# Epsilon as a 33rd column of the squares, in a decoder layer on one core

**Profiler page.** The page is one execution under the profiler, slowest core; times in us unless marked ns, Lnnn a source line. Parts: engine busy times, 40 slices in busy tenths (PEclk is TensorE's granted clock), DMA queues, the critical chain, the costliest instruction groups (busy, mean ns, idle before and its releaser), DMA issues.

```text
span 964.6 us, 19636 instructions
## 1 busy us (share of the span) xinstructions
PE 892.6 (93%) x7569; PEld 509.4 (53%) x7569; DVE 675.8 (70%) x1313; ACT 448.9 (47%) x748; POOL 482.8 (50%) x558
## 2 busy tenths in 40 slices
PE   1788999999999999999999898899999999999996
PEld 1455666666666666666666554444444444444442
DVE  6887888778887888778887749665554554445962
ACT  3645655666566665666566634222323333232210
POOL 1658877788778877788772420110620010004833
PEclk9988999999999999999999999999999999999998
DMA  7613000000000000000022026222462244236683
GB/s 271 191 55 139 5 20 17 21 3 18 16 18 13 8 18 16 18 3 18 16 69 91 12 69 259 88 88 88 118 188 88 93 169 130 87 114 202 195 258 103
DMA packets 42415, 81.90 MB, mean 85 GB/s; under 512 B 11778, under 2 KB 12098, under 8 KB 42370
## 3 DMA queue, kind: packets, MB, share of 16 engines
q1 hardware_dynamic: 37378, 66.58, 20.9%
q0 software_dynamic: 4992, 14.70, 5.3%
HBM read 67.62 MB, written 13.65 MB: 84 GB/s over the span
## 4 chain that ended last, share of the span: by engine, by line
PE 52%; POOL 24%; DVE 11%; issue 7%; ACT 3%; DMA 1%; POOLq 1%; SPq 0%; DVEq 0%; ACTq 0%
PE ps L1184 15%; PE ps L1186 15%; PE ps L1185 15%; POOL hrs L664 9%; POOL pr L724 4%; PE ps L1190 3%; POOL rstd L652 2%; POOL dk L680 1%; PE ps L1356 1%; POOL kraw L706 1%; POOL pr L726 1%; POOL od L698 1%; POOL vx L712 1%; POOL x_all L717 1%; POOL gate L692 1%
## 5 line engine op out<-in xcount | busy, mean ns | idle before, releaser
L1157 ACT ACTIVATE big<-ps 128x512 f32<-128x512 f32 x64 | 38.2, 597 | 226.4 <-PE ps L1186 226.4
L664 POOL TENSOR_TENSOR hrs<-hve,neg_half 128x16 f32<-128x16 f32 x43 | 133.4, 3103 | 3.4
L2218 DVE TENSOR_SCALAR big<-big 128x512 f16<-128x512 f32 x64 | 27.9, 435 | 109.2 <-ACT big L1157 105.9
L1184 PE MATMUL ps<-big,w1h 128*128 128x512 f16 x256 | 97.1, 379 | 0.8 <-DVE big L1695 0.8
L1184 PE MATMUL ps<-w2h,big 128*128 128x512 f16 x256 | 97.0, 379 | 0.2 <-DVE big L1695 0.2
L1185 PE MATMUL ps<-w2l,big 128*128 128x512 f16 x256 | 97.1, 379 | 0.0
L1186 PE MATMUL ps<-big,w1l 128*128 128x512 f16 x256 | 97.1, 379 | 0.0
L1185 PE MATMUL ps<-big,w1h 128*128 128x512 f16 x256 | 97.0, 379 | 0.0
L1186 PE MATMUL ps<-w2h,big 128*128 128x512 f16 x256 | 97.0, 379 | 0.0
L820 POOL DMA_INDIRECT y_fetched<-y_scratch,idx_get x32 | 39.3, 1228 | 96.8 <-DMA y_scratch<-big 87.4
L803 POOL DMA_INDIRECT big<-x_scratch,token_of x16 | 16.7, 1046 | 136.8 <-PE ps L1190 77.6
(11 more groups left out here) (342 smaller groups left out, 2399.9 us busy)
## 6 DMA issues: line engine op xcount, KB each, us to landing
wst<-in_w SPq DMA_DIRECT2D x28, 1024.0 KB, 5.3
x_scratch<-xn SPq DMA_DIRECT2D x16, 256.0 KB, 2.1
y_fetched<-in_w SPq DMA_DIRECT2D x4, 1024.0 KB, 14.5
out<-x_all SPq DMA_DIRECT2D x4, 1024.0 KB, 6.8
pr<-in_w_attn SPq DMA_DIRECT2D x3, 1024.0 KB, 8.3
x_all<-in_w_attn SPq DMA_DIRECT2D x3, 1024.0 KB, 11.4
x_all<-in_x SPq DMA_DIRECT2D x1, 3072.0 KB, 11.4
y_scratch<-big SPq DMA_DIRECT2D x12, 256.0 KB, 4.4
```

The lines of the kernel that those rows point to most:

```text
L664: pool.tensor_tensor(hrs[n][:, :], hve[n][:, :], neg_half[:, :], ALU.pow).then_inc(hdev[n], 1)
L1157: act.activation(hg[f % 2], psum[f % 2][:, 512:1024], ACT.Gelu, scale=UN).then_inc(hg_r, 1)
L1184: nc.tensor.matmul(o, lh, rh, start=first, stop=False)
```

**Old kernel.**

| | us |
|---|---|
| median of 3 executions (966.6 to 967.64) | 966.75 |
| the profiled execution, its own time | 966.36 |
| its span | 964.6 |
| TensorE busy | 892.6 (93%) |
| VectorE busy | 675.8 (70%) |
| GpSimd busy | 482.8 (50%) |
| ScalarE busy | 448.9 (47%) |
| GpSimd's power per head, 43 instructions | 133.4, 3103 ns each |

**Reference program.**

```python
def _ln(t, w, b):                       # t: (..., H=16, HD=32), EPS = 1e-6
    m = jnp.mean(t, axis=-1, keepdims=True)
    v = jnp.var(t, axis=-1, keepdims=True)
    return (t - m) * jax.lax.rsqrt(v + EPS) * w + b
q = _ln((x @ Wq + bq).reshape(b, s1, H, HD), qn_w, qn_b)
k = _ln(kv[..., :HD], kn_w, kn_b)       # 112 rows; 16 more with kn_dca_w, kn_dca_b
...
o = (o - mu) * jax.lax.rsqrt(var + EPS) # first attention, EPS = 1e-5
```

**Modification.** The squares of keys (`ksq`) and queries (`qsq`) get a 33rd column per head. It is set once to 32 times epsilon, and ScalarE writes only the other 32. VectorE's sum runs over 33 columns, and GpSimd takes the power of that sum. The output of the first attention (n = 0) keeps its addition. Two users of the old buffers as scratch at the start move to `pT[2]` and `pT[3]`.

```diff
-        hve = [sb(f"hve{n}", [P, HEADS]) for n in range(3)]
+        hve = sb("hve", [P, HEADS])
-        ksq = sb("ksq", [P, D])
+        ksq = sb("ksq", [P, HEADS, DV + 1])
-        qsq = sb("qsq", [P, D])
+        qsq = sb("qsq", [P, HEADS, DV + 1])
-        dca_o = [qraw[:, :], qsq[:, :], flat(kT), vx[1][:, :]]
+        dca_o = [qraw[:, :], flat(pT[2]), flat(kT), vx[1][:, :]]
-            return ksq[:, m:m + pieces[n][3] * HEADS]
+            return flat_p(pT[3])[:, m:m + pieces[n][3] * HEADS]
+            pool.memset(ksq[:, :, DV:DV + 1], DV * EPS_HEAD[1])
+            pool.memset(qsq[:, :, DV:DV + 1], DV * EPS_HEAD[2])
                 after(pool, hv[n], b)
-                pool.tensor_tensor(hve[n][:, :], hvar[n][:, :], eps_head[:, n, :], ALU.add).then_inc(hdev[n], 1)
-                after(pool, hdev[n], b, nth=1, per=2)
-                pool.tensor_tensor(hrs[n][:, :], hve[n][:, :], neg_half[:, :], ALU.pow).then_inc(hdev[n], 1)
+                if n == 0:
+                    pool.tensor_tensor(hve[:, :], hvar[0][:, :], eps_head[:, 0, :], ALU.add).then_inc(hdev[0], 1)
+                    after(pool, hdev[0], b, nth=1, per=2)
+                    pool.tensor_tensor(hrs[0][:, :], hve[:, :], neg_half[:, :], ALU.pow).then_inc(hdev[0], 1)
+                else:
+                    pool.tensor_tensor(hrs[n][:, :], hvar[n][:, :], neg_half[:, :], ALU.pow).then_inc(hdev[n], 2)
-                square(ksq[:, :], kraw[:, :], kb_r, s[0], hq[1])
+                square(ksq[:, :, 0:DV], heads(kraw[:, :]), kb_r, s[0], hq[1])
-                act.activation(qsq[:, :], c1, ACT.Square, scale=UN).then_inc(hq[2], 1)
+                act.activation(qsq[:, :, 0:DV], heads(c1), ACT.Square, scale=UN).then_inc(hq[2], 1)
-                dve.tensor_reduce(hvar[n][:, :], heads(sq[:, :]), AX.X, ALU.add).then_inc(hv[n], 1)
+                dve.tensor_reduce(hvar[n][:, :], sq[:, :, :] if n else heads(sq[:, :]), AX.X, ALU.add).then_inc(hv[n], 1)
```

More of the change, by code:

```diff
@@ L411, in decoder_layer, with flat_p @@
         POOL_CENTRED = (4, 5, 6)
+        def flat_p(t):
+            return t[:, :, :].rearrange("p k n -> p (k n)")
         def cent_means(n):
             m = POOL_CENTRED.index(n) * KC * HEADS
-            return ksq[:, m:m + pieces[n][3] * HEADS]
+            return flat_p(pT[3])[:, m:m + pieces[n][3] * HEADS]
         def cent_mean(n, i):
@@ L1053, in head_deviation @@
                 after(act, hv[n], s[0])
-                act.activation(hln[n][:, :], hvar[n][:, :], ACT.Ln, bias=eps_head[:, n, 0:1]).then_inc(hdev[n], 1)
+                act.activation(hln[n][:, :], hvar[n][:, :], ACT.Ln, bias=eps_head[:, 0, 0:1] if n == 0 else 0.0).then_inc(hdev[n], 1)
                 after(act, hdev[n], s[0], nth=1, per=2)
@@ L1966, in refined @@
                 after(dve, hdev[n], s[0], nth=2, per=2)
-                chained(dve.scalar_tensor_tensor(newton[n][:, :], hvar[n][:, :], DV * EPS_HEAD[n], hrs[n][:, :], ALU.add, ALU.mult))
+                chained(dve.scalar_tensor_tensor(newton[n][:, :], hvar[n][:, :], 0.0 if n else DV * EPS_HEAD[0], hrs[n][:, :], ALU.add, ALU.mult))
                 chained(dve.scalar_tensor_tensor(newton[n][:, :], newton[n][:, :], -0.5, hrs[n][:, :], ALU.mult, ALU.mult))
```

**Predicted.** It took nearly full TensorE, in fixed order with a period of about 31 us, as the bound. A gain of 0.35 us over 14 passes, 4.9 us, less half a microsecond, gave 962.3 us, range 959.5 to 965.5.

**Outcome.** The edit saved 0.86% of the run time.

The changed kernel took 959.65 us (median of 5, 958.86 to 960.3), the kernel before 967.64 us in the same comparison (median of 5). The ratio is 0.9914 with a 95% interval of 0.9886 to 0.9941: faster by 0.86%. The forecast was 962.3 us against 966.75, a gain of 0.46%.

The account below looks back on a forecast made before the run.

Parts of the forecast that it names:

- The keys: Key transposes on TensorE, idle 0.52 us: without the addition GpSimd's key power starts 0.30 us earlier, and they move by 0.30.
- The queries: Query transposes on TensorE, behind those of oT: they follow the key transposes' 0.30 us plus perhaps 0.1 of slack.
- The half microsecond taken off: Deduction from the summed gain of 4.9 us over 14 passes, because the first passes wait for weights.
- How far the queries can move: GpSimd's query power, behind two additions, can move 0.6 us; TensorE does not take all of it.
- The strongest way to end slower: Squares written 33 apart slow ScalarE or VectorE, holding query sums 0.5 us a period: about 969 us; slower by over 0.2%: 0.05.

**Why the gain was nearly twice the forecast.**

**The main cause.** Two GpSimd additions of 0.22 us, with some 0.07 us of hand-over each, stood in the loop that sets the period: TensorE's projection, VectorE's residual sum and row statistics, GpSimd's bias and probabilities, the two powers, VectorE's products, TensorE's transposes. GpSimd comes to the keys as late behind TensorE as before: 2.51 us after the query projection's bias matmul then, 2.52 after it now. Without the additions every period of about 31 us (from one such bias matmul to the next) is 0.525 us shorter: TensorE's wait for the keys shrinks by 0.30 and its gap ahead of the query transposes by 0.20. The period fell from 30.87 to 30.34 us. With both put back and all else of the change kept, the period was 30.87 us and the kernel took 968.12 us, as before.

**The keys: right.** It was said that the key transposes had idled 0.52 us for VectorE and would move by 0.30. They moved by 0.30, and with the keys' addition alone left out the period fell by 0.28 us.

**The queries: the step that failed.** The prediction said that the query transposes stand right behind those of oT (the output of the first attention), "begun at 236.37 and 0.66 long", so that TensorE itself is free only about then, and it allowed "perhaps 0.1" for slack. It summed 0.35 us a period, where 0.525 was measured. The 0.66 us is the duration of one group of four, whose end overlaps the next group's start. What counts is the distance of starts. A group of four that waits for nothing starts 0.50 us behind another: the key transposes began at 233.57, the next group at 234.07. The query transposes at 237.07 were 0.70 us behind 236.37, so TensorE idled 0.20 us there, though no wait is listed. The change took all of that: the same two groups start at 233.13 and 233.63 after it. With only the queries' addition left out the period fell by 0.22 us, with the keys' wait unchanged. The Trainium skill ("TensorE: Matmul & The Clock Gate", section "Back-to-back issue gap") keeps the latency of one matmul and the spacing of a stream apart, and says that the spacing is what matters for throughput. The trace agrees: matmuls of 512 columns last 0.38 us and start 0.21 to 0.23 apart.

**The half microsecond taken off: mis-sized.** 14 passes were counted, and half a microsecond was taken off because the first passes wait for weights. The first interval gained as the others did: it fell from 32.38 to 31.86 us, and was 32.43 with both additions put back. So the forecast's 0.35 x 14 - 0.5 = 4.4 us was in fact 0.525 x 13 + 0.52 = 7.35 us. Another 0.31 us, the lead of the changed kernel before its first interval, makes 7.65; whether the change brings that is not shown, as the first bias matmul comes 0.57 us later than before in the trace with both additions put back.

**How far the queries can move: the limit right, the size not.** It was said that the query power can move 0.6 us and that TensorE would not take all of it. VectorE's query product came 0.94 us earlier, as the power itself also became shorter, 2.9 instead of 3.24 us, which was not foreseen, and TensorE took 0.51. After the change the product is ready 0.48 us before TensorE comes to it.

**The strongest way to end slower did not come about.** The squares written 33 apart take ScalarE 623 and 579 ns, before 622 and 578; the sums of queries take VectorE 702 ns instead of 685. The kernel that kept these forms and both additions had the old period of 30.87 us. (The times of squares and sums are medians.)

**What to carry to other kernels.**

A gap of TensorE between two groups of matmuls is read from the distance of their starts, compared with the same group where nothing is waited for. The durations overlap and hide a gap, and the list of waits can leave it out. In a software pipeline a small operation of a side engine is worth its time in every period if the chain through it ends the bottleneck's wait. It is worth that only up to the point where the bottleneck would have come by itself: 0.51 of 0.94 us here. Where totals spread by the granted clock, the period from start to start in the loop still separates variants, here of 30.59 and 30.65 us, each read from one trace; two traces of kernels that were to have the same period gave 30.87 both.

**What the runs showed of the hardware.**

**The power of GpSimd lasts longer when it starts inside a VectorE product.** From 100 to 500 us, each query power behind an addition took 3.24 us and each one directly behind the key power 2.9. In the kernel before, the query power started at 233.05, while VectorE's key product, which reads two operands from SBUF, ran from 232.82 (0.70 us):

```profile
232.82 0.70 DVE L1770 SCALAR_TENSOR_TENSOR kraw<-kraw,hrs 128x512 f32<-128x512 f32 x1 [1.04 <-POOL hrs L664]
```

With the addition left out for the queries the power starts at the end of the key power, 0.06 us ahead of that product (231.63 against 231.69 where the queries alone go without), and takes 2.90 us. So leaving out the additions took both of them and 0.33 us of power off the queries' way: 0.30 + 0.30 + 0.33 is the 0.94 us, to rounding, by which the query product came earlier.

The start inside the product decides, not the addition, as the first pass shows. After the change, a query power without an addition started 0.22 us into the product and took 3.22 us; a power of the first attention started 0.24 us into a longer VectorE instruction, also with two operands from SBUF, and took 4.84 us:

```profile
76.95 0.68 DVE L1778 SCALAR_TENSOR_TENSOR kraw<-kraw,hrs 128x512 f32<-128x512 f32 x1
77.17 3.22 POOL L672 TENSOR_TENSOR hrs<-hvar,neg_half 128x16 f32<-128x16 f32 x1 [1.38 <-DVE hvar L1774]
...
81.98 2.31 DVE L1703 SCALAR_TENSOR_TENSOR wl<-x_all,wh 128x2048 f16<-128x2048 f32 x1
82.22 4.84 POOL L670 TENSOR_TENSOR hrs<-hve,neg_half 128x16 f32<-128x16 f32 x1
```

In the first pass of the kernel before, it was the addition that started inside the product; it took 0.59 instead of 0.22 us, and the power behind it 2.92:

```profile
77.30 0.68 DVE L1770 SCALAR_TENSOR_TENSOR kraw<-kraw,hrs 128x512 f32<-128x512 f32 x1
77.46 0.59 POOL L662 TENSOR_TENSOR hve<-hvar,eps_head 128x16 f32<-128x16 f32 x1 [1.05 <-DVE hvar L1766]
78.14 2.92 POOL L664 TENSOR_TENSOR hrs<-hve,neg_half 128x16 f32<-128x16 f32 x1
```

Each time the GpSimd instruction is longer by what was left of the VectorE instruction at its start, less some 0.15 us: 0.33 of 0.47 us at 233.05, 0.31 of 0.46, 1.93 of 2.07, 0.37 of 0.52. Not every VectorE instruction does this. The key power of the kernel before started at 229.87, inside two VectorE copies that read one operand from SBUF and one from PSUM, and took its 2.92 us:

```profile
229.15 1.92 DVE L1844 COPY_PREDICATED scm<-causal,ps 128x512 f32<-128x512 int32 x2
```

The Trainium skill ("SBUF — State Buffer", section "Who interferes with whom") states that a VectorE instruction with two SBUF inputs contends with a GpSimd one that reads SBUF, and that the order of issue decides who blocks. The trace agrees where the product came first: 3.24 against 2.90 us. Where the power came first the product was not held up, as it lasts 0.70 us in both orders. That a shared port is the cause was not isolated here. The 0.33 us did not bring in the gain either way: without it the query product would have been done at 233.15 + 0.33 = 233.48, still ahead of TensorE at 233.63. This last is worked out from the trace and was not run.

**The clock fell in one of two nearly equal drains.** Two kernels had the same 1.04 and 1.61 us of TensorE work in the four microseconds from 538 to 542 us: the changed kernel with the keys' addition alone put back, and that with the queries' addition alone put back. In the profiled execution of the first, 13.6 us at 1.2 GHz followed, and in that of the second none. What decides it stays open. The stretch cost some 4 to 5 us: from the last bias matmul of the query projection to the end that execution took 436.0 us, and the other four traces 430.6 to 431.8. That is about as much as putting either addition back. The twelve executions of this kernel spread over 8 us at mean clocks of 0.982 to 0.992; for the others no trace shows where the clock was lower.
